# Choosing two experts with eight-largest instructions in a two-layer attention and mixture-of-experts kernel

### What is the reference?

```python
# layer 0: experts of 432 to 1584 hidden units, silu(g) * u, two of eight by softmax
logits = jnp.einsum('btc,ec->bte', x, router_W)      # x is the normalised token
gate = jax.nn.softmax(logits, axis=-1)
topk_val, topk_idx = jax.lax.top_k(gate, 2)          # weights are used as they are
for e in range(8):
    w = jnp.sum(jnp.where(idx == e, val, 0.0), axis=-1)
    h = silu(x @ gates[e].T) * (x @ ups[e].T) @ downs[e].T
    out = out + w[:, None] * h
return x + out
# layer 1: experts of 768 hidden units, relu, the two weights divided by their sum
probs = softmax(xr @ gate_w.T + gate_b); topv, topi = top_k(probs, 2)
topv = topv / sum(topv)
# around both: t = t + ffn((t - mean) / sqrt(var + 1e-5))
```

### What was edited?

1. The router weights are centred ahead of the product: DVE makes `router` = weights minus their mean over the channels (one instruction in the place of line 682), PE multiplies the raw turned x with it, and one DVE instruction for each tile (rstd and bias) gives the logits. Line 709 goes.
2. `nc.vector.max` gives the eight largest of each row in order, `max_index` their positions. One comparison of the first two positions with 0 to 7 for both tiles (`hits`) and one addition make the mask.
3. exp (ACT), and the gates (`weigh_gates`) no longer stand ahead of the mask. The gates are computed between the two batches of `chosen`; the sum of the softmax is not needed in layer 1, where the two weights are divided by their own sum.
4. Norm 1 or 3: DVE writes the rounded xn_hi straight from x. ACT makes the unrounded xn (scale rstd, bias minus mean times rstd, which one DVE instruction provides), and DVE instead of POOL subtracts the two to xn_lo, behind the mask. The doubled 64 channels go: the second half of the gather takes columns 64 to 191, and both copies of `xe_lo` read its upper 64 partitions.
5. POOL adds acc = x + xn in layer 0 behind the 16 `weighted` and not ahead of them.
6. The four pairs of `weighted` are turned one slot later each or more, all in PSUM bank 7.
7. KEEP_ROUTE 15 becomes 6, KEEP_PLACE 3 becomes 5.

```diff
-KEEP_START, KEEP_SCORES, KEEP_ROUTE, KEEP_PLACE, KEEP_NORM = 12, (10, 7), 15, 3, 16
+KEEP_START, KEEP_SCORES, KEEP_ROUTE, KEEP_PLACE, KEEP_NORM = 12, (10, 7), 6, 5, 16
...
-        picks = sb("picks", [TT, E])
-        ranked = sb("ranked", [TT, E])
+        top8 = sb("top8", [TT, E])
+        index8 = sb("index8", [TT, E], mybir.dt.uint32)
+        hits = sb("hits", [TT, 2, E])
         mask = sb("mask", [TT, E], BF16)
-        router_sum = sb("router_sum", [E])
+        router = sb("router", [2, E])
...
-        PAIR_AT = ((0, 0), (0, 1), (1, 0), (2, 0))
+        PAIR_AT = ((0, 1), (1, 0), (2, 0), (3, 0))
...
-            return bank[(7, 6, 7, 7)[pair]]
+            return bank[7]
...
-                    pool.wait_ge(xn_ready, xn_count(n))
-                    pool.wait_ge(xn_rounded, layer + 1)
-                    nc.gpsimd.tensor_tensor(xn_lo, xn[:], xn_hi.bitcast(F32), ALU.subtract).then_inc(xn_split, 1)
-                    if layer == 0:
-                        pool.wait_ge(xn_split, 1)
-                        pool.wait_ge(xnT_psum, 2)
-                        nc.gpsimd.tensor_tensor(acc, x[:], xn[:, :, 0:C], ALU.add).then_inc(acc_ready, 1)
                     pool.wait_ge(place_ready, layer + 1)
                     pool.wait_ge(gate_ready, layer + 1)
                     pool.wait_ge(probsT_psum, (layer + 1) * HEADS)
...
                     for e in range(E):
                         for t in range(TT):
                             nc.gpsimd.tensor_scalar(weighted[:, t, e, :], places, place[:, t, e:e + 1], gate[:, t, e:e + 1],
                                                     ALU.is_equal, ALU.mult).then_inc(weighted_ready, 1)
+                    if layer == 0:
+                        pool.wait_ge(xn_ready, xn_count(1))
+                        pool.wait_ge(xnT_psum, 2)
+                        nc.gpsimd.tensor_tensor(acc, x[:], xn[:], ALU.add).then_inc(acc_ready, 1)
...
-                for t in range(TT):
-                    act.wait_ge(logit_ready, TT * layer + t + 1)
+                act.wait_ge(mean_ready, layer + 1)
+                for t in range(TT):
+                    nc.scalar.activation(xn[:, t, :], x[:, t, :], ACT.Identity, bias=minus_mean[:, t:t + 1],
+                                         scale=rstd[:, t:t + 1]).then_inc(xn_ready, 1)
+                act.wait_ge(top_ready, layer + 1)
+                for t in range(TT):
                     nc.scalar.activation(ex[:, t], logit[:, t], ACT.Exp, bias=neg_top[:, t:t + 1],
                                          accum_out=total[:, t:t + 1]).then_inc(exp_ready, 1)
...
                 dve.wait_ge(rstd_ready, n + 1)
-                for t in range(TT):
-                    nc.vector.tensor_scalar(xn[:, t, 0:C], x[:, t, :], mean_var[:, t, 0:1], rstd[:, t:t + 1],
-                                            ALU.subtract, ALU.mult).then_inc(xn_ready, 1)
-                    if n % 2 == 1:
-                        nc.vector.tensor_scalar(xn[:, t, C:C + CL], x[:, t, P:C], mean_var[:, t, 0:1], rstd[:, t:t + 1],
-                                                ALU.subtract, ALU.mult).then_inc(xn_ready, 1)
+                if n % 2 == 1:
+                    nc.vector.scalar_tensor_tensor(minus_mean[:], mean_var[:, :, 0], -1.0, rstd[:], ALU.mult, ALU.mult).then_inc(mean_ready, 1)
+                    dve.wait_ge(scores_psum, (n // 2 + 1) * HEADS)
+                for t in range(TT):
+                    ins = nc.vector.tensor_scalar((xn_hi if n % 2 == 1 else xn)[:, t, :], x[:, t, :], mean_var[:, t, 0:1], rstd[:, t:t + 1],
+                                                  ALU.subtract, ALU.mult)
+                    ins.then_inc(xn_rounded if n % 2 == 1 else xn_ready, 1)
...
-                nc.vector.tensor_scalar(router_sum[:], bank[5][:, TT * E:(TT + 1) * E], -1.0, None, ALU.mult)
+                nc.vector.scalar_tensor_tensor(router[0:CH], bank[5][0:CH, TT * E:(TT + 1) * E].unsqueeze(1).to_broadcast([CH, 2, E]), -1.0 / C,
+                                               att[0:CH, :, W_ROUTER:W_ROUTER + E], ALU.mult, ALU.add).then_inc(router_ready, 1)
                 normalise(1, slice(2 * HB, HEADS))
...
-            def round_xn(layer):
-                dve.wait_ge(xn_ready, xn_count(2 * layer + 1))
-                dve.wait_ge(scores_psum, (layer + 1) * HEADS)
-                nc.vector.tensor_copy(xn_hi, xn[:]).then_inc(xn_rounded, 1)
             def route(layer):
-                dve.wait_ge(logit_psum, layer + 1)
                 done = [steps[0]] * TT
                 def both(make):
                         dve.wait_ge(vec_step, done[t])
                         done[t] = tick(make(t))
-                both(lambda t: nc.vector.scalar_tensor_tensor(logit[:, t], router_sum[:], mean_var[:, t, 0:1], bank[5][:, t * E:(t + 1) * E],
-                                                              ALU.mult, ALU.add))
-                both(lambda t: nc.vector.scalar_tensor_tensor(logit[:, t], logit[:, t], rstd[:, t:t + 1], par[:, layer, B_GATE:B_GATE + E],
-                                                              ALU.mult, ALU.add))
-                for t in range(TT):
-                    dve.wait_ge(vec_step, done[t])
-                    nc.vector.tensor_reduce(neg_top[:, t:t + 1], logit[:, t], AX_X, ALU.max, negate=True).then_inc(logit_ready, 1)
-                for t in range(TT):
-                    dve.wait_ge(exp_ready, TT * layer + t + 1)
-                    done[t] = tick(nc.vector.reciprocal(total[:, t:t + 1], total[:, t:t + 1]))
-                both(lambda t: nc.vector.tensor_scalar(gate[:, t], ex[:, t], total[:, t:t + 1], None, ALU.mult))
-                rank = small[:, 4:4 + E]
-                for k, values in enumerate((gate, tmp)):
-                    both(lambda t: nc.vector.tensor_reduce(top[:, t:t + 1], values[:, t], AX_X, ALU.max))
-                    both(lambda t: nc.vector.scalar_tensor_tensor(ranked[:, t], values[:, t], top[:, t:t + 1], rank, ALU.is_equal, ALU.mult))
-                    both(lambda t: nc.vector.tensor_reduce(rank_top[:, t:t + 1], ranked[:, t], AX_X, ALU.max))
-                    if k == 0:
-                        both(lambda t: nc.vector.tensor_scalar(picks[:, t], ranked[:, t], rank_top[:, t:t + 1], None, ALU.is_equal))
-                        both(lambda t: nc.vector.scalar_tensor_tensor(tmp[:, t], picks[:, t], -2.0, gate[:, t], ALU.mult, ALU.add))
-                for t in range(TT):
-                    dve.wait_ge(vec_step, done[t])
-                    nc.vector.scalar_tensor_tensor(mask[:, t], ranked[:, t], rank_top[:, t:t + 1], picks[:, t], ALU.is_equal, ALU.add).then_inc(picked, 1)
-                dve.wait_ge(picked, TT * (layer + 1))
-                last = nc.vector.tensor_tensor(gate[:], gate[:], mask[:], ALU.mult)
-                if layer == 1:
-                    step(last)
-                    step(nc.vector.tensor_reduce(red[:, 4], gate[:], AX_X, ALU.add))
-                    step(nc.vector.reciprocal(red[:, 5], red[:, 4]))
-                    last = nc.vector.tensor_tensor(gate[:], gate[:], red[:, 5].unsqueeze(2).to_broadcast([P, TT, E]), ALU.mult)
-                last.then_inc(gate_ready, 1)
+                dve.wait_ge(logit_psum, layer + 1)
+                both(lambda t: nc.vector.scalar_tensor_tensor(logit[:, t], bank[5][:, t * E:(t + 1) * E], rstd[:, t:t + 1],
+                                                              par[:, layer, B_GATE:B_GATE + E], ALU.mult, ALU.add))
+                both(lambda t: nc.vector.max(top8[:, t], logit[:, t]))
+                both(lambda t: nc.vector.max_index(index8[:, t], top8[:, t], logit[:, t]))
+                dve.wait_ge(vec_step, done[TT - 1])
+                step(nc.vector.tensor_tensor(hits[:], small[:, 4:4 + E].unsqueeze(1).unsqueeze(1).to_broadcast([P, TT, 2, E]),
+                                             index8[:, :, 0:2].unsqueeze(3).to_broadcast([P, TT, 2, E]), ALU.is_equal))
+                nc.vector.tensor_tensor(mask[:], hits[:, :, 0], hits[:, :, 1], ALU.add).then_inc(picked, 1)
+                nc.vector.tensor_scalar(neg_top, top8[:, :, 0], -1.0, None, ALU.mult).then_inc(top_ready, 1)
+                dve.wait_ge(xn_ready, xn_count(2 * layer + 1))
+                dve.wait_ge(xn_rounded, TT * (layer + 1))
+                nc.vector.tensor_tensor(xn_lo, xn[:], xn_hi.bitcast(F32), ALU.subtract).then_inc(xn_split, 1)
+                dve.wait_ge(picked, layer + 1)
                 dve.wait_ge(place_psum, layer + 1)
                 nc.vector.scalar_tensor_tensor(place[:], bank[4][:, 0:TT * E].rearrange("p (t e) -> p t e", e=E), 1.0, mask[:],
                                                ALU.add, ALU.mult).then_inc(place_ready, 1)
                 dve.wait_ge(place_ready, layer + 1)
+            def weigh_gates(layer):
+                dve.wait_ge(exp_ready, TT * (layer + 1))
+                step(nc.vector.tensor_tensor(gate[:], ex[:], mask[:], ALU.mult))
+                if layer == 1:
```

(28 more changed lines are left out.)

30 lines of the change are left out of this document (14 added, 16 removed).

### What did one profiled run look like?

The page is one execution under the profiler, slowest core; times in us unless marked ns, Lnnn a source line. Parts: engine busy times, 40 slices in busy tenths (PEclk is TensorE's granted clock), DMA queues, the critical chain, the costliest instruction groups (busy, mean ns, idle before and its releaser), DMA issues.

```text
span 242.5 us, 4306 instructions
## 1 busy us (share of the span) xinstructions
PE 222.1 (92%) x1608; PEld 200.1 (83%) x1608; DVE 110.5 (46%) x368; ACT 66.7 (27%) x193; POOL 41.0 (17%) x62
## 2 busy tenths in 40 slices
PE   7999899868999999999999989798785999999993
PEld 7799777557888999999999779566474999999992
DVE  2341687468722222222222326848488637433321
ACT  2031277413222222221212213566210022110110
POOL 4220300014970000000000023000034950000000
PEclk9996899997999999999999999859998899999999
DMA  6999999914000000000000002999400000500001
GB/s 167 378 433 426 433 446 438 412 29 127 0 3 0 0 3 1 3 0 0 3 0 0 7 3 78 433 418 428 206 0 1 1 3 0 195 3 0 0 3 39
DMA packets 4491, 31.04 MB, mean 128 GB/s; under 512 B 584, under 2 KB 2064, under 8 KB 2192
## 3 DMA queue, kind: packets, MB, share of 16 engines
q1 hardware_dynamic: 4464, 30.69, 32.0%
HBM read 30.50 MB, written 0.20 MB: 127 GB/s over the span
## 4 chain that ended last, share of the span: by engine, by line
PE 81%; DVE 8%; ACT 4%; POOL 4%; issue 3%; DVEq 0%; ACTq 0%; POOLq 0%
PE bank L1163 16%; PE bank L1150 12%; PE bank L1148 7%; PE bank L1152 7%; PE bank L932 6%; PE bank L1001 6%; PE bank L1171 5%; PE bank L956 4%; PE bank L1052 4%; PE bank L986 4%; PE bank L1013 3%; POOL scratch L443 3%; PE bank L1135 2%; PE bank L1180 1%; ACT scratch L520 1%
## 5 line engine op out<-in xcount | busy, mean ns | idle before, releaser
L1163 PE MATMUL bank<-w,scratch 128*96 128x192 f32 (+2 forms) x228 | 52.0, 330 | 0.0
L1150 PE MATMUL bank<-xe_lo,w 128*128 128x192 f32 (+3 forms) x168 | 43.3, 339 | 0.0
L766 DVE TENSOR_TENSOR scratch<-scratch,bank 128x96 f32<-128x96 f32 (+5 forms) x60 | 15.2, 253 | 53.4 <-ACT scratch L478 52.5
L1163 PEld LDWEIGHTS bank<-w,scratch 128*96 128x96 f32 (+2 forms) x228 | 30.7, 164 | 1.5 <-issue 0.3
L1148 PE MATMUL bank<-scratch,w 128*128 128x96 f32 (+3 forms) x168 | 30.7, 264 | 0.0
L478 ACT ACTIVATE scratch<-bank 128x96 f32<-128x96 f32 (+5 forms) x60 | 15.0, 250 | 55.5 <-PE bank L1152 55.5
L1148 PEld LDWEIGHTS bank<-scratch,w 128*128 128x128 f32 (+3 forms) x168 | 27.8, 185 | 2.7 <-issue 2.7
L1152 PE MATMUL bank<-scratch,w 128*128 128x96 f32 (+3 forms) x168 | 29.9, 259 | 0.0
L1152 PEld LDWEIGHTS bank<-scratch,w 128*128 128x128 f32 (+3 forms) x168 | 29.0, 185 | 0.4
L932 PE MATMUL bank<-ones 128*128 128x128 f32 x162 | 25.1, 323 | 1.4 <-POOL ones L391 1.4
L932 PEld LDWEIGHTS bank<-ones 128*128 128x128 f32 x162 | 24.1, 236 | 1.4 <-POOL ones L391 1.4
(11 more groups left out here) (163 smaller groups left out, 265.7 us busy)
## 6 DMA issues: line engine op xcount, KB each, us to landing
w<-experts_dram SPq DMA_DIRECT2D x9, 1152.0 KB, 12.2
w<-experts_dram SPq DMA_DIRECT2D x1, 3624.0 KB, 40.7
w<-experts_dram SPq DMA_DIRECT2D x1, 3024.0 KB, 32.8
w<-experts_dram SPq DMA_DIRECT2D x1, 2496.0 KB, 26.2
w<-experts_dram SPq DMA_DIRECT2D x1, 2016.0 KB, 20.7
w<-experts_dram SPq DMA_DIRECT2D x1, 1704.0 KB, 16.6
w<-experts_dram SPq DMA_DIRECT2D x1, 1416.0 KB, 12.0
w<-experts_dram SPq DMA_DIRECT2D x1, 1272.0 KB, 9.0
```

Source lines behind the costliest of these rows:

```text
L766: nc.vector.tensor_tensor(hidden[0:m, n % RING, 0], silu_g[0:m, n % 2, :], up_bank(n)[0:m, 1], ALU.mult).then_inc(sems["hidden_vec"], 1)
L1150: nc.tensor.matmul(tile.rearrange("p u s -> p (u s)"), w0[:, begin + short:begin + short + m], lo.rearrange("p u s -> p (u s)"), start=Fal ...
L1163: ins = nc.tensor.matmul(y_bank(e)[0:SLOTS, 0:C], hidden[0:m, n % RING, u], w0[0:m, begin + at:begin + at + C], start=t == 0 and u == 0, s ...
```

### How long did it take before?

| | before |
|---|---|
| median of three runs | 244.79 us (244.36 to 250.05) |
| the profiled execution, as timed | 244.58 us |
| its span in the profile | 242.5 us |
| PE busy | 222.1 us, 92% |
| DVE busy | 110.5 us, 46% |
| ACT busy | 66.7 us, 27% |
| POOL busy | 41.0 us, 17% |
| mean granted TensorE clock | 0.955 |
| HBM read | 30.50 MB |

### What happened to the run time?

The edit saved 3.6% of the run time.

| | before | after |
|---|---|---|
| median | 245.24 us (244.36 to 250.05, 4 runs) | 238.42 us (235.63 to 243.84, 4 runs) |
| the profiled execution, as timed | 244.58 us | 235.63 us |
| its span | 242.5 us | 233.6 us |
| PE busy | 222.1 us | 216.7 us |
| DVE busy | 110.5 us | 103.6 us |

The ratio after to before is 0.964, with a 95% interval of 0.959 to 0.970: faster by 3.6%. 0.964 of the 244.79 us of the start is 236.0 us; the forecast was 236.2.

What follows compares the result with a forecast made beforehand. PE holds 81% of the chain; the gain was sought in the two passages between attention and stream, where the chain leaves PE. 244.58 - 3.4 (layer 0) - 5.05 (layer 1), with 0.1 given back: 236.2 us, range 234.8 to 239.3.

Steps and rivals of the forecast that it cites:

- the stall of 0.37 us at pair 1: Layer 0 stream: PE's wait for POOL's eighth `weighted` goes, bringing layer 0's gain from 3.0 to 3.4 us.
- Up to the mask: Router product to mask, both layers: fewer DVE instructions put the mask 4.15 and 4.13 us earlier.
- The term for MAX_INDEX: DVE chain before the mask: 0.6 us for a pair, between bounds of 0.20 and 1.3.
- The ones in the way in layer 0: Layer 0, PE queue: twelve matmuls on ones run until 55.2 us, holding the counts and place until about 55.7.
- Gates behind the mask: Layer 1: 0.73 us won because gates no longer stand between mask and place.
- The gather no longer at half clock in layer 1: Layer 1: 1.5 us won as DVE no longer waits for the gather, near 3.3 us at full clock.
- The turned pairs: Stream: no PE wait on `weighted` at the new steps; layer 0's pair 1 asked for at 65.3 us.
- POOL's hold: Line 711's pair, 1.32 and 1.30 us beside POOL's xn_lo; the logit pair takes 0.35 with POOL idle.
- The clock: Rival, chance 0.20: one or two more half-speed dips over gather or stream, giving 237.7 to 239.5 us.
- Dear instructions: Rival, chance 0.07: before the mask, MAX_INDEX costs 2.5 in place of 0.6, losing 1.9 us a layer: 240.0 us.
- POOL late at pair 1: Rival, chance 0.07: layer 0 `weighted` slowed, PE waits a microsecond, the rest goes to a clock dip: about 239 to 240.
- the stream at 1.2 GHz: Rival, chance 0.04: layer 0's stream stays at half clock after little activity, giving 245 us and more.

Runs made afterwards that it cites:

- the run with 4 and 4: Changed kernel with DVE's count instructions behind the first xe_lo, gates moved, and layer 0 ones at 4 and 4 calls for 6 and 5: 234.91 to 241.28 us.
- the selection alone: Kernel before with only MAX and MAX_INDEX on the gates, one comparison and one addition replacing nine pairs: median 244.34 us, ratio 0.998.
- the shared hold: Kernel before with one more wait, so POOL begins xn_lo only after the logits' row maxima: 247.27, 250.83, 242.17, 242.24 and 244.71 us.
- three series: Changed kernel as it is, measured three times: first measurement (median 238.42 us) and two repetitions (234.97 to 240.84 us, 235.12 to 244.52 us).

### Why was the prediction right?

**The sum.** Forecast 236.2 us, range 234.8 to 239.3; the ratio gives 236.0, the profiled execution has 235.63. From the two profiled executions the gain is 8.95 us, for a forecast of 8.35: 3.4 in layer 0, 5.05 in layer 1, less 0.1. Both executions have equally long half-speed stretches in the two attention parts (13.6 us in each), so that scatter is not in the difference. By the traces, layer 0: the router product starts 0.17 us earlier (52.01 to 51.84, not attributed), its passage is 3.20 us shorter (forecast 3.0), the stall of 0.37 us at pair 1 is gone (forecast 0.37). Layer 1: its passage is 5.87 us shorter (forecast 5.05). That makes 9.6 us, and the start of the last combination on PE is 9.75 us earlier (238.35 to 228.60); the span shrank by only 8.9, since what follows, from the start of the last addition to the end of the output's transfer, took 3.84 us (229.76 to 233.6) instead of 2.98 (239.52 to 242.5). This last piece takes between 2.97 and 4.06 us in the 14 profiles of this case, 3.19 and 4.06 us in the two variants of the kernel before, so it scatters whatever the kernel, and nothing ties its 0.9 us to the change. The forecast came out nearly exact because the larger gain in layer 1 and this loss cancel, which is luck; the gain up to the last combination was forecast 1.4 us too small. The prediction also took its forecast to hold for the median. The medians of the changed kernel are 237.91 to 239.28 us, since it had no term for how often attention falls to half speed.

**Up to the mask: the mechanism right, the terms 0.35 us too dear.** Forecast 2.69 us behind the product's start in both layers, measured 2.34 and 2.36. Behind the end of the product that is 1.31 us, outside the 1.5 to 1.9 that the prediction named as its sign. The term for MAX_INDEX was mis-sized: 0.6 taken, 0.28 to 0.4 measured (0.28 as an added pair; 0.4 from the first load at 53.39 to hits at 53.79, with the wait). From start to start, in the rows of layer 0: product 1.03, gap 0.04 (0.06 forecast), logit pair 0.27 (0.35), MAX pair 0.21 (0.25), MAX_INDEX pair 0.40 (0.6), hits 0.22 and mask 0.17 (0.2 each), in all 2.34. The Trainium skill, "VectorE: DVE Perf Modes", section "Two Vector instructions with no wait between them", calls the operation two instructions, a load of the values and the search. The trace agrees: MATCH_VALUE_LOAD at 0.08 and FIND_INDEX8 at 0.16 us; but the load is much shorter than the small instructions of 0.25 to 0.35 a pair from which the prediction estimated 0.5 to 0.7.

**The ones in the way in layer 0: right.** Forecast that they end 3.2 us behind the product's start and hold place; they end at 3.37, and DVE waits 0.69 us for the counts. The run with the old numbers shows the mechanism larger (a wait of 4.07 us, the passage about 3.0 us longer at a like clock), the run with 4 and 4 in reverse (no wait, 0.55 us less). The clock fell somewhat earlier than forecast: the half microsecond from 53.0 has a mean of 0.70, so at about 53.2 and not 53.6 us.

**Gates behind the mask: right.** The forecast was 0.73 us in layer 1; undoing it cost 0.69 there and nothing in layer 0.

**The gather no longer at half clock in layer 1: right in size, but not for sure a gain of the change.** 4.82 us became 3.50, because no half-speed stretch lies there. The prediction tied that to PE's idle stretch in front of the mask, which has shrunk, and layer 1 of the run without any ones supports this: PE idle for 1.42 us, the clock falls 1.1 us into that stretch, and the gather runs at half. But two versions of the kernel before, the selection alone and the shared hold, with PE still idle for about 1.3 and 1.9 us in front of the mask (2.3 in the kernel before), also had the gather at the full clock, 3.24 and 3.25 us. So an idle stretch there does not decide by itself whether the clock falls. There is one profile of the kernel before, and so it is open how often its gather is at half clock: of the 5.87 us, about 1.6 (4.82 less 3.24) may not be the change's.

**The remaining 0.5 us of layer 1** lies between mask and first products, 5.10 us for a forecast of 5.58: `chosen` begins 0.65 us behind the mask (forecast 0.88) and the steps of the gates and of the counts take 0.2 or less each.

**The turned pairs: right.** At the new steps no wait was forecast, and PE has none; pair 1 is turned at 65.39 us for a forecast of 65.3. At the old steps PE waits 0.91 us in layer 0, so that moving them was needed too.

**POOL's hold: right in kind, incomplete.** The slow pair of line 711 is POOL's doing, as its start beside POOL's suggested. But taking POOL away from that one line in the kernel before brings 0 and 0.5 us, not 1.0: the next instruction of the kind is held. In the changed kernel POOL stands idle from 52.18 to 57.32 us, over the whole chain. What it would cost there with xn_lo on it no run shows, since in the run that put it back POOL was done before `hits`.

**The rivals.** The clock does take time in many executions: nine of the 14 of the changed kernel are above 238 us, and the medians of its three series (237.91 to 239.28 us) lie in that rival's span of 237.7 to 239.5. Only a small part of what was measured is the rival's mechanism, a longer stretch in a passage (1.16 us in layer 0 in one of three profiles). In that profile most is attention at half speed, and the kernel before scatters in the same way (241.85 to 251.25 us). Dear instructions, POOL late at pair 1 and the stream at 1.2 GHz did not come.

**What the parts are worth.** Selection alone brings 1.1 us up to the mask in each layer and nothing that can be measured in the time. The whole without the new numbers of ones loses 1.9 us in layer 1 and about 3.0 in layer 0, nearly all that layer 0 had gained; layer 1 keeps 4.0 us. So in layer 0 the short chain pays only with PE's queue cleared in front of the counts. The order of the gates is worth 0.7 us in layer 1. What the centred router weights, the exp behind the mask and xn_hi straight from x are worth singly no run shows.
